# Carried sums in float32 quadrants, and LoRA factors split as one stacked tile

### What does this kernel compute?

```python
# L0: masked softmax pooling, one score per token
scores = tanh(x @ W1 + b1) @ v                 # [B, S]
p = softmax(where(mask(type), scores, -1e30))  # mask is l<=j, l>=j or l!=j by the batch's type
x = x + (p @ x) / count(mask)
# L1: one 256x256 matrix a batch, taken by its category
x = x + x @ W[cat] + b[cat]
# L2: two dense layers (256 -> 1024 -> 256) with rank-16 corrections, common and by expert
h = relu(x @ wi.T + 2*(x @ ca.T) @ cb.T + 2*(x @ Ea[e].T) @ Eb[e].T)
x = x + h @ wo.T + 2*(h @ ca2.T) @ cb2.T + 2*(h @ Ea2[e].T) @ Eb2[e].T
# L3: a Laplacian along tokens and features and a reaction term
x = x + zX*lap_x(x) + zY*lap_y(x) + zR*x*(1 - x)
```

### What does the change do?

The carried sums take the tokens as loaded (`xn`, with two columns of ones added) and the exponentials, both in float32: four matmuls, each into its own 32 rows of the output, replace twelve. `e_hi`, `e_lo` and the zero-padded `e4_hi`, `e4_lo` go, with their splits on VectorE and one of two spreads on ScalarE; the exponentials are taken while spreading. The rows of `coef` and the constants are put in a new order for it.

The two LoRA factors, expert rows only, come as one tile of 128 rows (64 of `la`, 64 of `lb`) and 1280 columns. One ScalarE and one VectorE instruction split it, a step before its use, and two transfers within SBUF place the halves in `la` and `lb`. The common rows go the same way once at the start.

```diff
-                pe.wait_ge(s["e4_hi_done"], n + 1)
-                pe.wait_ge(s["e4_lo_done"], n + 1)
-                pe.wait_ge(s["h_hi_done"], n + 1)
-                pe.wait_ge(s["h_lo_done"], n + 1)
+                pe.wait_ge(s["e4_done"], n + 1)
+                pe.wait_ge(s["ld_xn"], 16 * (n + 1))
                 for j in range(J):
-                    cols = slice(j * P, (j + 1) * P)
-                    mm = split_matmul(xb[0][:, 0:ND], e4_hi[:, cols], e4_lo[:, cols], h_hi[:, j, :], h_lo[:, j, :],
-                                      j == 0, j == J - 1)
+                    mm = pe.matmul(xb[0][j * Q:(j + 1) * Q, 0:ND], e4[:, j, :],
+                                   xn[:, slot, j, :], start=True, stop=True)
...
+            def put_lora(n):
+
+                sp.wait_ge(s["lora_done"], n + 2)
+                need(sp, s["fold_mm"], NFOLD * n)
+                split = lora_at[lora_kind(n)][1]
+                rows = slice(0, 4 * RC) if isinstance(n, int) and n < 0 else slice(4 * RC, 8 * RC)
+                for to, half in ((la, slice(0, 4 * RC)), (lb, slice(4 * RC, 8 * RC))):
+                    sp.dma_start(to[rows, :].bitcast(F32), split[half, :].bitcast(F32)).then_inc(s["lora_put"], 16)
...
             def step(b, l3=True, xn_left=True):
                 slot = b & 1
-                load_lora(b + 1)
+                if xn_left:
+                    load_lora(b + 2)
                 if l3:
                     shift(b - 1)
+                put_lora(b + 1)
                 load_wc(b + 1, 1 - slot)
...
-                if i in (0, 2):
-                    pe.wait_ge(s["lora_done"], 4 * n + i + 2)
+                if i == 0:
+                    pe.wait_ge(s["lora_put"], PUTS * 16 * (n + 2))
...
-            def round_lora(n, g):
-
-                if g == 0:
-                    act.wait_ge(s["ld_lora"], 2 * 16 * (n + 1))
-                need(act, s["fold_mm"], NFOLD * n - 2 + 2 * g)
-                for i, cols in enumerate(LORA[g]):
-                    part, raw = ((la, la_raw), (lb, lb_raw))[i]
-                    act.activation(part[:, cols], raw[:, cols], ACT.Copy,
-                                   scale=cf[:, CF_SIGN + i:CF_SIGN + i + 1]).then_inc(s["lora_hi_done"], 1)
+            def round_lora(n):
+
+                kind = lora_kind(n)
+                raw, split = lora_at[kind]
+                if kind == "common":
+                    act.wait_ge(s["ld_common"], 16)
+                else:
+                    act.wait_ge(s["ld_lora"], 16 * (n + 1))
+                if not (isinstance(n, int) and n <= 0):
+                    act.wait_ge(s["lora_put"], PUTS * 16 * (n + 1))
+                act.activation(split, raw, ACT.Copy, scale=cf[:, CF_SIGN:CF_SIGN + 1]).then_inc(s["lora_hi_done"], 1)
...
-            def spread_first():
...
-            def split_e(g):
...
-            split_lora(0, 0)
+            split_lora(-1)
+            split_lora(0)
             finish_x1(0, 1)
-            split_lora(0, 1)
             split_x1(0)
...
-                split_lora(n, 0)
                 split_hidden(b, 3)
-                split_lora(n, 1)
                 add_w(n, 0)
...
                 split_hidden(b, 7)
+                if not last and lora_left:
+                    split_lora(n + 1)
                 if not first:
                     finish_out(b - 1)
                 split_x2(n)
```

More of the change, by code:

```diff
@@ L44 @@
 CF_ID, CF_TOK = 0, P
-CF_LO, CF_SIGN = CF_TOK + J, CF_TOK + J + 2 + 1
-CF_CLO, CF_CSIGN, CF_PICK = CF_SIGN + 3, CF_SIGN + 3 + B, CF_SIGN + 3 + 2 * B
+CF_LO, CF_SIGN = CF_TOK + J, CF_TOK + J + 2
+CF_CLO, CF_CSIGN, CF_PICK = CF_SIGN + 2, CF_SIGN + 2 + B, CF_SIGN + 2 + 2 * B
 CF_N = CF_PICK + J
@@ L53 @@
 GROUPS = [range(0, 2), range(2, B)]
-EX = P + 1
 WS = 4
@@ L57 @@
 SHIFTS = 6
-ALPHA_N = D + F
-BETA_N = F + D
+LN = D + F
+PUTS = 2
 def need(eng, sem, value):
@@ L69, in build @@
 def build(nc, xT_d, xn_d, cf_d, cb_d, typeq_d, types_d, ids_d, z_d, w1_d, b1v_d, wc_d, bc_d, wi_d, wo_d,
-          la_common_d, la_expert_d, lb_common_d, lb_expert_d, out_d):
+          lora_common_d, lora_expert_d, out_d):
     with ExitStack() as ctx:
@@ L108, in build @@
         e_in = sb("e_in", [P, 2, B, J])
-        e_all = sb("e_all", [P, 2, B, J])
-        e_hi = sb("e_hi", [P, 2, B, J], F32R)
-        e_lo = sb("e_lo", [P, 2, B, J], F32R)
         zeros = sb("zeros", [P, S], BF16)
@@ L119, in build @@
         coef = [sb(f"coef{g}", [P, S], F32R) for g in range(2)]
-        e4_hi = sb("e4_hi", [P, J * EX], F32R)
-        e4_lo = sb("e4_lo", [P, J * EX], F32R)
+        e4 = sb("e4", [P, J, Q])
         cs = sb("cs", [P, ND], F32R)
@@ L124, in build @@
         tanhT = sb("tanhT", [A, 2, S])
-        xn = sb("xn", [P, 2, J, D])
+        xn = sb("xn", [P, 2, J, ND])
         h_hi = sb("h_hi", [P, J, ND], F32R)
@@ L148, in build @@
         wo_lo = sb("wo_lo", [P, KF, D], F32R)
[L149 to L152, removed]
+        lora_raw = sb("lora_raw", [P, LN])
+        lora_split = sb("lora_split", [P, LN], F32R)
+        la = sb("la", [P, LN], F32R)
+        lb = sb("lb", [P, LN], F32R)
         hid_hi = sb("hid_hi", [P, 2, S], F32R)
@@ L176, in build @@
         proj_mm score_mm turned tanh_done scol_done sel_done m3_done srow_used
-        spread_mm e_in_done e_done e_lo_done coef_raw_done coef_hi_done coef_done
+        spread_mm e_in_done coef_raw_done coef_hi_done coef_done
         carry_mm logit_mm num_mm turn_mm l1_mm fold_mm hid_mm out_mm
         h_hi_done exp_done c_hi_done x1_hi_done x2_done x2_hi_done hid_hi_done w_hi_done lin_done wc_hi_done
-        h_lo_done e4_hi_done e4_lo_done c_done p_hi_done p_lo_done x1_done x1_lo_done x2_lo_done hid_lo_done w_sum_done
+        h_lo_done e4_done c_done p_hi_done p_lo_done x1_done x1_lo_done x2_lo_done hid_lo_done w_sum_done
         x3_done quad_done out_done dve_step den_step prod_done
-        zeros_done warm_zero end_out end_x3 end_lin end_y end_stored e4_zero ones_done lora_hi_done lora_done
+        zeros_done warm_zero end_out end_x3 end_lin end_y end_stored xn_ones ones_done lora_hi_done lora_done lora_put
         wc_res_done wc_lo_done w_lo_done srow_step pick_started mid_done mid_placed negmax_done sel_f_done
@@ L195, in build, with lora_kind @@
         fold_at = {f: i for i, f in enumerate(FOLDS)}
-        LORA = [(slice(0, D), slice(0, F)), (slice(D, D + F), slice(F, F + D))]
+        lora_at = {"common": (w_sum[:, :, :].rearrange("p w s -> p (w s)")[:, 0:LN], wo_hi[:, :, :].rearrange("p k d -> p (k d)")[:, 0:LN]),
+                   "expert": (lora_raw[:, :], lora_split[:, :])}
+        def lora_kind(n):
+            return "common" if isinstance(n, int) and n < 0 else "expert"
         def group(n):
@@ L204, in score_bank @@
             return ob[:, 1, :] if g else tb_[:, 0, :]
-        def spread(e4):
-            return e4[:, :].rearrange("p (j x) -> p j x", x=EX)[:, :, 0:P:J]
         def wfold(f, part):
@@ L238, in load_xn @@
                     sp.wait_ge(s["x1_done"], J * (n - 1))
-                sp.dma_start(xn[:, ds(slot, 1)], xn_d[ds(n, 1)].rearrange("b p j d -> p b j d")).then_inc(s["ld_xn"], 16)
+                sp.dma_start(xn[:, ds(slot, 1), :, 0:D], xn_d[ds(n, 1)].rearrange("b p j d -> p b j d")).then_inc(s["ld_xn"], 16)
             def load_wc(n, slot):
@@ L250, in load_lora @@
                 expert = sp.value_load(ids[0:1, ds(n + B, 1)], min_val=0, max_val=NEXP - 1)
-                need(sp, s["lora_done"], 4 * n)
-                for raw, expert_d in ((la_raw, la_expert_d), (lb_raw, lb_expert_d)):
-                    sp.dma_start(raw[4 * RC:, :], expert_d[ds(expert, 1)].rearrange("e r n -> (e r) n")).then_inc(s["ld_lora"], 16)
+                if not (isinstance(n, int) and n == 0):
+                    sp.wait_ge(s["lora_done"], n + 1)
+                sp.dma_start(lora_raw[:, :], lora_expert_d[ds(expert, 1)].rearrange("e p n -> (e p) n")).then_inc(s["ld_lora"], 16)
+            def put_lora(n):
[5 more added lines that the diff above has]
+                    sp.dma_start(to[rows, :].bitcast(F32), split[half, :].bitcast(F32)).then_inc(s["lora_put"], 16)
             load_xT(0)
@@ L268, in _ @@
             load_xT(4)
-            for raw, common_d in ((la_raw, la_common_d), (lb_raw, lb_common_d)):
-                sp.dma_start(raw[0:4 * RC, :], common_d).then_inc(s["ld_common"], 16)
+            sp.dma_start(lora_at["common"][0], lora_common_d).then_inc(s["ld_common"], 16)
             sp.wait_ge(s["ld_ids"], 16)
@@ L280, in _ @@
             load_xn(1, 1)
+            put_lora(-1)
+            put_lora(0)
+            load_lora(1)
             def shifts(half):
@@ L383, in spread_maxima, with carry_sums @@
                     .then_inc(s["spread_mm"], 1)
-            def carry_sums(n):
+            def carry_sums(n, slot):
                 need(pe, s["x2_done"], C * n)
@@ L389, in carry_sums @@
                 if isinstance(n, int) and n == 0:
-                    pe.wait_ge(s["ones_done"], 2)
```

(98 more changed lines are left out.)

### What did one profiled run look like?

How to read it: one execution, slowest core, us unless ns; L and a number is a source line. 1 busy time by engine, 2 the same in 40 slices (tenths; PEclk the granted TensorE clock), 3 DMA queues, 4 the chain that set the end, 5 groups by cost and what they waited for, 6 DMA issues and landing times.

```text
span 313.0 us, 5087 instructions
## 1 busy us (share of the span) xinstructions
PE 289.1 (92%) x1387; PEld 226.3 (72%) x1395; DVE 246.0 (79%) x382; ACT 180.5 (58%) x307; POOL 208.5 (67%) x168
## 2 busy tenths in 40 slices
PE   7759999979699999999999999999999999999960
PEld 2434667868587888787878888788878887888840
DVE  4898689899988977797779777977697869874366
ACT  2234666855577567855685568565856585465220
POOL 4397118387239973998389937993699469925622
PEclk9996999999999999999999999999999999999995
DMA  6999142011014007300640055005500540012022
GB/s 171 306 252 403 49 93 91 3 44 41 2 41 129 2 0 205 117 0 1 177 141 0 0 153 158 7 0 141 149 29 0 146 105 0 1 69 67 0 100 102
DMA packets 11633, 27.36 MB, mean 87 GB/s; under 512 B 3570, under 2 KB 3954, under 8 KB 11362
## 3 DMA queue, kind: packets, MB, share of 16 engines
q1 hardware_dynamic: 11618, 27.19, 29.6%
HBM read 18.79 MB, written 4.19 MB: 73 GB/s over the span
## 4 chain that ended last, share of the span: by engine, by line
PE 74%; DVE 16%; issue 4%; ACT 4%; DMA 1%; SPq 1%; DVEq 0%; ACTq 0%
PE rb L334 8%; PE rb L335 8%; PE rb L333 8%; PE ob L333 8%; PE ob L334 8%; PE ob L335 8%; PE xb L333 4%; PE xb L335 4%; PE xb L334 4%; PE rb L343 3%; PE tb L467 3%; PE tb L472 2%; PE tb L441 2%; DVE w_sum L1020 1%; PE xb L430 1%
## 5 line engine op out<-in xcount | busy, mean ns | idle before, releaser
L709 ACT ACTIVATE hid_hi<-rb 128x512 fp32r<-128x512 f32 x64 | 38.4, 600 | 60.5 <-PE rb L335 60.4
L1209 POOL TENSOR_TENSOR wi_lo<-w_sum,wi_hi 128x512 fp32r<-128x512 f32 x32 | 41.1, 1304 | 44.8 <-ACT wi_hi L716 44.8
L1209 POOL TENSOR_TENSOR wo_lo<-w_sum,wo_hi 128x512 fp32r<-128x512 f32 x32 | 48.2, 1529 | 26.4 <-ACT wo_hi L716 26.4
L1026 DVE SCALAR_TENSOR_TENSOR hid_lo<-rb,hid_hi 128x512 fp32r<-128x512 f32 x64 | 43.8, 685 | 23.4 <-ACT hid_hi L709 23.3
L333 PE MATMUL ob<-hid_hi,wo_hi 128*128 128x512 f32 x128 | 52.3, 408 | 0.1
L334 PE MATMUL ob<-hid_lo,wo_hi 128*128 128x512 f32 x128 | 50.1, 392 | 0.0
L335 PE MATMUL ob<-hid_hi,wo_lo 128*128 128x512 f32 x128 | 50.1, 392 | 0.0
L333 PE MATMUL rb<-x_hi,wi_hi 128*128 128x512 f32 x128 | 50.0, 391 | 0.0
L335 PE MATMUL rb<-x_hi,wi_lo 128*128 128x512 f32 x128 | 49.9, 390 | 0.0
L334 PE MATMUL rb<-x_lo,wi_hi 128*128 128x512 f32 x128 | 49.9, 390 | 0.0
L333 PEld LDWEIGHTS ob<-hid_hi,wo_hi 128*128 128x128 f32 x128 | 24.1, 188 | 5.4 <-issue 0.5
(11 more groups left out here) (173 smaller groups left out, 639.4 us busy)
## 6 DMA issues: line engine op xcount, KB each, us to landing
scratch<-xT_dram SPq DMA_DIRECT2D x8, 512.0 KB, 8.5
xn<-xn_dram SPq DMA_DIRECT2D x8, 512.0 KB, 4.1
x_next<-x SPq DMA_DIRECT2D x16, 224.0 KB, 2.5
out_dram<-scratch SPq DMA_DIRECT2D x7, 512.0 KB, 2.6
la_raw<-la_expert_dram SPq DMA_DIRECT2D x8, 320.0 KB, 4.1
lb_raw<-lb_expert_dram SPq DMA_DIRECT2D x8, 320.0 KB, 5.0
wc_raw<-wc_dram SPq DMA_DIRECT2D x8, 256.0 KB, 2.6
wi<-wi_dram SPq DMA_DIRECT2D x1, 1024.0 KB, 14.7
```

The lines of the kernel that those rows point to most:

```text
L709: act.activation(hid_hi[:, k % 2, :], rb[k % 2][:, :], ACT.Relu).then_inc(s["hid_hi_done"], 1)
L1026: v.scalar_tensor_tensor(out=hid_lo[:, k % 2, :], in0=rb[k % 2][:, :], scalar=0.0, in1=hid_hi[:, k % 2, :].bitcast(F32), op0=ALU.max, op1= ...
L1209: pool.tensor_tensor(wfold(FOLDS[i], "lo"), w_sum[:, i % WS, :], wfold(FOLDS[i], "hi").bitcast(F32), ALU.subtract).then_inc(s["w_lo_done"], 1)
```

### How long did it take before?

| what | value |
|---|---|
| median of 3 runs | 316.57 us (315.15 to 318.11) |
| the profiled execution | 314.82 us, span 313.0 us |
| mean granted TensorE clock | 0.978 |
| TensorE matmul busy | 289.1 us, 92% |
| VectorE busy | 246.0 us, 79% |
| GpSimd busy | 208.5 us, 67% |
| ScalarE busy | 180.5 us, 58% |
| DMA moved | 27.36 MB, mean 87 GB/s |

### Did it help?

Run time went up by 1.6%.

The changed kernel takes 322.62 us, median of 4 runs (320.94 to 326.07), beside 317.18 us for the kernel before (median of 4, 315.15 to 318.11); the ratio is 1.0162 with a 95% interval of 1.0083 to 1.0241, so it is slower.

The account below looks back on a forecast made before the run. It took TensorE to bound the kernel from about 78 us on. Sums' saving 3.7 us plus fold waits 1.5 us minus start charge 1.5 us gave 3.7 us; leaning slightly further for the quadrants, it predicted 312.5 us, range 307 to 317.5.

Parts of the forecast that it names:

- the charge for the start: Before the first fold, issued at 43.98 us: two whole splits and four 320 KB transfers must land first; 1.5 us charged.
- the way to a slower kernel: Float32 matmuls unoverlapped, 0.37 us a step lost; first fold waits some 3 us; late split delays next batch: about 321 us; slower 0.12.
- TensorE's own issue time counts in full: Steady steps: TensorE bounds, so replacing twelve matmuls (1.43 us) by four (0.90 us) saves 0.53 us a batch.
- The estimate of 0.90 us for the four: Carried sums: four float32 matmuls of 258 columns at 0.23 us each, scaled from projections starting 0.45 us apart.
- The steady gain: Carried sums on the bound path: 0.53 us a batch, 3.7 us over seven; possibly twice that if four quadrants overlap.
- the folds' old waits: TensorE waited 2.0 us in all for VectorE's LoRA splits; 1.5 us of it counted as gained.
- The split itself: VectorE's LoRA split: one pass over 1280 columns in place of 2 x (1.711 + 1.027) us, about 2.7 us a step less.

### Why was the prediction wrong?

It said 312.5 us (307 to 317.5) and a kernel faster by more than 1% with a chance of 0.58; the kernel takes 322.62 us beside 317.18.

**The main cause.** In the start and the first two steps the new LoRA splits stand in VectorE's program ahead of remainders that TensorE is waiting for, and TensorE's clock falls to half at the waits. The split of batch 1 stands ahead of the row maxima and of the first hidden remainder: 1.96 us of waiting for ScalarE and 2.09 us of work, so that VectorE began that remainder at 60.79 us, where the kernel before had begun it at 54.64, and TensorE waits 4.13 us for it. The split of batch 2 stands ahead of the remainder of x2: the wait there is 4.29 us in place of 2.63. The splits of the start stand ahead of the second half of batch 0's attention rows and end at 39.7 us, so TensorE's transposes wait 0.50 us for those rows, the transfers land late, and the first fold waits 2.17 us. After the waits of 4.13 and 4.29 us matmuls start 0.43 us apart in place of 0.23, which is 1.5 us more in step 0 and 2.0 us in step 1. From the start of batch 0's first transpose to that of batch 2's, the two steps took 10.1 us longer than before. With only the places of those splits moved (on VectorE all of them, on ScalarE that of batch 1, and one load issued behind one pair of transfers), and the quadrants, the stacked tile and the transfers kept, the kernel took 316.02 us beside 316.28 for the kernel before, ratio 1.0002 (0.997 to 1.0035), where the change gave 1.0162. This reordered kernel shows that the order makes the loss; how much of it is waits and how much the clock behind them is read from the trace alone.

**The step that failed: the charge for the start.** The prediction set 1.5 us against the start, for two splits and four transfers ahead of the first fold. Measured, the first two steps lost 10.1 us. The first fold's own wait was near the charge, 2.17 us. What was missed is that the diff also puts a third split into the start, which no fold there needs, ahead of the row maxima and so ahead of a remainder that TensorE needs (4.13 us of wait), and that a wait of TensorE can also cost clock (1.5 and 2.0 us). The diff showed the third split's place; the prediction looked only for what the first fold waits for. The split in front of the x2 remainder it did name, but only as part of the way to a slower kernel, beside float32 matmuls that run one after another at 0.45 us each; the trace refutes those with 0.58 us for all four. The 321 us that it gave for that way lie near the 322.62 us measured, with the mechanism half right.

**"TensorE's own issue time counts in full" was wrong too.** This is the term that added 0.53 us for each of seven batches. The four float32 matmuls of the carried sums took 0.58 us where the twelve before took 1.43, so 0.85 us a step was to be had. The estimate of 0.90 us for the four held two errors against each other: it took the four records of the projections in the trace for four matmuls, where they are two of two records each, so that at their pace the sums would take 1.8 us; but the quadrants overlap. And the 0.85 us did not count in full: with the carried sums alone changed the kernel took 315.25 us beside 316.23, ratio 0.9978 (0.9948 to 1.0008), where seven times 0.85 us would be 6 us. The distance from the last folds of a batch to the first fold of the next stayed at 9.39 us, and the folds waited 6.7 us in seven waits for VectorE's LoRA split. Busy tenths of 9 and no idle time listed for TensorE did not mean that TensorE alone set the pace: VectorE's split into `lb`, the fold's operand, ended 0.14 us before the fold started (131.62 and 131.76 us) in the kernel before, and the same 0.14 us before it with the sums alone (134.38 and 134.52 us). In these steady steps the fold had been waiting for VectorE all along, and the sums' matmuls only filled the time.

**The steady gain was about right, by another road.** 3.7 us were forecast for seven batches and 1.5 us for the folds' old waits. Five steady steps took 156.78 us in place of 160.11, 0.67 us a step. That is more than with the sums alone changed (159.42 us): it needs both, the sums' time on TensorE and the split off VectorE's path. In the changed kernel a distance from the last folds to the next first fold is 8.47 us (132.40 to 140.87) where it was 9.39. The split itself became 3.9 us a batch shorter (1.61 us in place of 5.48), where 2.7 us were forecast. The folds' wait did not go, it changed its releaser: 4.2 us in all for the transfer, 2.2 of them at the first fold, in place of 2.0 us for VectorE.

**What the chain of waits says of the transfers.** The chain that ended last gives 7% of the span to the transfer into `lb`, 22 us. TensorE waited for it 4.2 us. The chain goes back through a transfer for its whole length where that landed last, however short the wait; with the waits for it at 5.2 us the reordered kernel was still 1.6% faster than the changed one.

**What stays open.** What each of the three places costs by itself. Moving the split of batch 1 alone took the ratio from 1.0162 to 1.011; moving the split behind the x2 remainder alone left it at 1.0162; moving the splits of the start alone gave 1.0182; two of them together gave 1.0078 and all three 1.0002. The parts do not add, since a spared wait shows only if the clock stays up behind it, and that differed between executions: the same 2.2 us wait was followed by full clock in the profiled execution of the changed kernel and by half clock in those of three kernels with one or two of the moves. Half clock in step 1 came with the sums alone too, behind a wait of 2.8 us with LoRA as before (step 1 took 37.17 us in place of 35.34), so the 2.0 us there can't be put down to the split alone. Whether the reordering costs some of the steady gain is open as well: five steady steps took 158.20 us in the reordered kernel and 156.78 in the changed one, each in one execution.

### What carries over to other kernels?

When work moves to an earlier place in an engine's program, look at what stands behind it there, on every engine, and above all in the first steps, where the order differs from the steady one: a 2 us instruction ahead of a remainder that TensorE needs costs its wait for its input as well. Before counting TensorE's saved time in full, measure the distance between two events on either side of the saving and ask which other engine ends at the same moment; an engine whose result comes just as TensorE gets there shows no wait at all. Price a wait of TensorE at more than its length, since the matmuls behind it may run at half clock: here 1.5 and 2.0 us came on top of waits of 4.13 and 4.29 us.

### What did the runs show of the hardware?

Four float32 matmuls of 258 columns, each with 32 output rows in its own quadrant, took 0.58 us from the first start to the next matmul. A float32 matmul is two records in these traces: the two of a projection (512 columns, 64 output rows) are four records of 0.59 us that take 1.93 us, so a record starts every 0.45 us and a matmul costs 0.89 us. At that pace the four sums would take 4 x 0.89 x 258 / 512 = 1.8 us (an estimate), three times what they took. So the quadrants overlap, unless fewer output rows alone make a matmul shorter; no run has the four in one quadrant. The Trainium skill, "TensorE: Matmul & The Clock Gate", section "Why this matters for your kernels", says that small outputs put at partitions 0, 32, 64 and 96 run concurrently; this case's trace agrees, with the 0.58 us. The Trainium skill, "FP8 and Floating Point Precision", section "TensorE Precision Notes", gives true float32 four passes; the trace agrees, with 0.89 us for 512 columns where a float32r matmul of 512 columns starts every 0.23 us.

TensorE's granted clock fell from 1.00 to 0.50 (from 2.4 to 1.2 GHz) at waits of some microseconds, but not at a fixed point of them. With the wait of 4.13 us it fell after work had begun again: it was still 1.00 at 61 to 62 us, 0.59 in the next microsecond, 0.50 until 65 us. With the wait of 4.29 us (89.88 to 94.17 us) it fell while TensorE still stood: 0.95 at 92 to 93 us, 0.50 in the next microsecond. With a wait of 2.63 us in the kernel before it stayed at 1.00; with 2.83 us in the reordered kernel it fell. The Trainium skill, "TensorE: Matmul & The Clock Gate", section "What's actually happening", has activity release a throttle that is the default; the trace agrees that idle time brings the lower level back, with the 0.50 inside the wait of 4.29 us.

Transfers of 320 KB within SBUF took 3.4 and 4.4 us from issue to landing for the first and the second of a pair, only 0.6 to 0.7 us less than the same size from HBM (4.1 and 5.0 us in the kernel before; all are medians).
